# Zero products on TensorE between the pieces of work in the first 40 microseconds of an eight-core transformer kernel

## The chip, the cores and the metric

The kernel runs on all eight cores of one Trainium2 chip. Each core computes on its own: two cores share one of the four sequences, so each core runs the first two layers of the model over its whole sequence and the last two over its half of the queries. No data goes between cores. The metric is device time in microseconds (us) of the slowest core; a kernel's time is the median over several runs.

An engine has its own queue of instructions and takes them in order. TensorE (PE) multiplies, VectorE (DVE), ScalarE (ACT) and GpSimd (POOL) work on elements, SyncE (SP) and at times ACT issue the DMA transfers. Engines wait for each other on semaphores. TensorE's clock has two levels here, 1.2 and 2.4 GHz; the profile shows the granted share, 0.5 or 1.0, as "PEclk".

## The reference

Four layers in a row over x of shape (4, 1024, 128), each with a residual and a LayerNorm around it:

```
x = layernorm(x + L0_attn(x))  # 4 transformer blocks inside: 16 heads of 8, causal with ALiBi, FFN 512, GELU
x = layernorm(x + L0_ffn(x))   # gated ternary FFN, 128 -> 512 -> 512 -> 512 -> 128
x = layernorm(x + L1_attn(x))  # differential attention, 16 heads of 8, no mask
x = layernorm(x + L1_ffn(x))   # switch FFN, 8 experts, 512 wide
```

Inside the first of them, each block starts with what the first 40 us of the kernel do: `xn = layer_norm(x)`, `q, k, v = xn @ Wi.T + bi`, `scores = q k^T / sqrt(8) + mask`, softmax, `attn @ v`.

## The kernel before

**Tiling.** The 1024 positions are 8 tiles of 128 rows. They go through in three blocks of 4, 2 and 2 tiles (`BLOCK_TILES`). A "side" is one block's work between two attentions; the first three sides, 0 to 2, hold only what precedes the first attention: LayerNorm on DVE and POOL, `turn2` (transposes of the normalised tiles `xhat` on PE), a copy to `xnT` on ACT, then on PE `q`, `k` (matmuls with the block's columns moving) and `v` (one matmul for each tile). q and k are then split into three bf16 parts (lines 1621 and 1628 on ACT, 1889 and 1894 on DVE for block 0, 1221 and 1227 on POOL for the others), and each part goes by DMA into the buffers `q_buf` and `k_buf`, from which scores are computed.

**Attention.** A "unit" is four heads of one block; unit 0 to 3 are those of block 0 in layer 0. For each unit, scores are computed twice. First with queries on the partitions (`score`, line 1295, with the mask added by small matmuls of line 1324), only for the row maxima, which DVE takes from PSUM (`maxima`, lines 1749 and 1755). The unit's maxima go on by `found` (DVE, line 1765), `split` (POOL, 1138 and 1140), `turn_max` (a transpose on PE, line 1365), a copy (DVE, 1780) and a DMA of `maxT` into `q_buf`. Then scores come again with keys on the partitions (`turned`, line 1308), ACT takes their exponentials (`probs`, line 1639), and PE multiplies these with the values (`values`, line 1353), in the PSUM bank `PV_BANK`.

**Order.** A planner decides the order of tasks on each engine when the kernel is built. On PE, a task `fill` writes one PSUM bank of scores, or two whose heads lie in different halves of the array's rows (64 rows each); seven banks go round, and a `fill` waits for the bank's last reader and, for `turned`, for the maxima. The loop at the end of PE's program runs `plan.order["PE"]` one task after the other.

**Zero products.** `keep_busy(n)` multiplies a 128 x 128 f32 tile of zeros with itself n times into `PV_BANK`, which nothing reads then. The kernel before calls it twice: 13 of them before all other work, and 3 inside `turn2(0)`, behind the transposes of block 0. An f32 matmul shows as two records in the trace.

Of the kernel before, what the change touches and what calls it, by code (L numbers as in the profile page):

```python
# [74 lines left out]
SWITCH = 0.10  # L75
TABLE = 1.28
RUN = 3
KEEP = 2


# [19 lines left out]
def token_cols(t):  # L100
    return slice((t % 4) * P, (t % 4 + 1) * P)
# [160 lines left out]
class Plan:  # L262
# [23 lines left out]
    def value(self, signal, task):  # L286

        return self.totals_at[signal, task]
# [84 lines left out]
    def issue_tensor(self, can, now):  # L373
        free = sum(b[0] <= now + 1e-9 for b in self.banks_free)
        pick = self.next_fill(can, free)
        starved = self.open["score"] + self.open["turned"] < 2
        if not (pick and (starved or 0 < self.fills < RUN)):
            same = {t for t in can if self.tasks[t]["mode"] == self.mode}
            for task in sorted(can, key=lambda t: (self.tasks[t]["rank"][0] - KEEP * (t in same), self.tasks[t]["rank"][1])):
                d = self.tasks[task]  # L380
# [371 lines left out]
def build(nc, x_in, own_in, layer_wi, layer_wo, layer_f1, layer_f2, layer_cols, layer_rows,  # L752
# [4 lines left out]
    with ctx:  # L757
# [51 lines left out]


        hids = [sb(f"hid{c}", [P, FT, n * P]) for c, (_, n) in enumerate(CHAIN_TILES)]
        q32s, k32s = ([sb(f"{x}32_{c}", [P, n * P]) for c, (_, n) in enumerate(CHAIN_TILES)] for x in "qk")
        q_parts, k_parts = ([sb(f"{x}_part{c}", [P, 3, n * P], BF16) for c, (_, n) in enumerate(CHAIN_TILES)] for x in "qk")
        q32, k32, q_part, k_part = q32s[0], k32s[0], q_parts[0], k_parts[0]

# [39 lines left out]
        def bank(i):  # L855
            return psum[:, i * 512:(i + 1) * 512]
# [46 lines left out]
        plan = make_plan(units, sides)  # L903
# [147 lines left out]
        with nc.Block() as block:  # L1051
# [203 lines left out]
            def _(pe):  # L1255
                pe = Passed(pe)

                def keep_busy(n):

                    for t in range(n):  # L1260
                        nc.tensor.matmul(bank(PV_BANK)[:, token_cols(t)], zeros[:, :], zeros[:, :], start=True, stop=True)

                def into_bank(item):

                    if plan.lodger[item]:
                        pe.wait_ge(*emptied(plan.lodger[item]))
                    return bank_of(item)
# [108 lines left out]
                def turn_tiles(dst, src):  # L1376
                    for t in range(src.stop - src.start if isinstance(src, slice) else src.shape[1]):
                        mm = nc.tensor.transpose(dst[:, token_cols(t)], src[:, t, :], ident[:, :])  # L1378
                    mm.then_inc(C["full"], 1)
# [40 lines left out]
                def turn2(k):  # L1420
                    a = sides[k]
                    dst = into_bank(("turn2", k))
                    if a.project == 0:
                        pe.wait_ge(S0["ident"], 16)
                    pe.wait_ge(C[f"xhat{a.chain}"], value(f"xhat{a.chain}", ("norm", k, "second", a.nt - 1)))
                    turn_tiles(dst, xhat[:, a.own, :])
                    if k == 0:
                        keep_busy(3)

                def project(o):  # L1430
                    def run(k):
# [117 lines left out]
                def expert_out(b, e):  # L1549
                    dst, src = into_bank(("e_out", b, e)), experts_hidden(b, e)  # L1550
                    pe.wait_ge(M["e_gelu"], max(value("e_gelu", ("e_gelu", b, e, f)) for f in range(FT)))
                    for t in range(OWN):
# [4 lines left out]

                does = {"fill": fill, "values": values, "turn_max": turn_max, "turn_out": turn_out, "turn": turn, "proj": proj,
                        "turn_norm": turn_norm, "hidden": hidden_, "ffn2": ffn2, "turn2": turn2, "q": project(0), "k": project(1),
                        "v": project_values, "t_turn": tern_turn, "gate": gates("gate", tw1), "up": gates("up", tw2),  # L1560
                        "h1": layer("h1", th1, lambda h: hidB[h], "mul"), "h2": layer("h2", th2, lambda h: hidA[:, :, tern_cols(h)], "g1"), "w3": w3, "p_turn": turn_projected,
# [2 lines left out]
                pe.wait_ge(S0["memset"], 2)  # L1564
                keep_busy(13)
                pe.wait_ge(S0["memset"], MEMSETS)
                for what, *at in plan.order["PE"]:
                    does[what](*at)

            @block.scalar  # L1570
            def _(e):
# [610 lines left out]
```

## Time and profile before

| | |
|---|---|
| median of 3 runs | 791.46 us (789.33 to 793.33) |
| the profiled execution | 789.03 us |
| its span on the slowest core (core 3) | 787.2 us |
| spans of the eight cores | 782.7 to 787.2 us |
| PE busy | 740.8 us, 94% of the span |
| DVE, ACT, POOL busy | 76%, 70%, 24% |

The profiled execution is 1.8 us longer than the span of its slowest core, and 2.4 us shorter than the median of the runs. Busy time of PE counts matmuls from start to modelled end, so that it includes stretches in which PE could start another matmul.

### The profile page before, as it was taken

To read this page: it belongs to the slowest core of one execution; us is meant where nothing else is said; L and a number is where in the kernel's file an instruction comes from. 1 tells how busy PE (TensorE), PEld (TensorE's weight loads), DVE (VectorE), ACT (ScalarE), POOL (GpSimd) and SP (SyncE) were. 2 spreads that over 40 slices of the span, in tenths; PEclk is the share of its full clock that TensorE was granted. 3 is DMA by queue.
4 is the path that set the end of the run, shared out by engine and by line. 5 is a ranking of instruction groups with operands and counts; after the bars stand their busy time and mean duration, and the time that the engine had idled before them with its cause. 6 is when DMAs were issued, how large, how long until landed. Compare 5 with 4: busy or idle time off the path is not lost.

```text
span 787.2 us, 20027 instructions; the slowest of 8 cores (782.7 to 787.2 us)
## 1 busy us (share of the span) xinstructions
PE 740.8 (94%) x7868; PEld 427.1 (54%) x7868; DVE 597.7 (76%) x1491; ACT 552.1 (70%) x1070; POOL 186.7 (24%) x309
## 2 busy tenths in 40 slices
PE   6799999999999999999999999988999999898996
PEld 5455455655555655546565555543553443334996
DVE  5789999999889988878989889822265779990433
ACT  3267878978887889887888897982341477578542
POOL 2213223414414233322421512130110102320000
PEclk8689999999999999999999999999999998999999
DMA  8445212010102110100210110020111120000000
GB/s 177 103 124 171 67 41 83 23 26 6 42 2 62 30 46 3 29 19 19 73 37 12 36 39 2 9 82 7 54 54 61 55 61 2 2 2 2 1 7 7
DMA packets 38556, 33.04 MB, mean 42 GB/s; under 512 B 6976, under 2 KB 33600, under 8 KB 38208
## 3 DMA queue, kind: packets, MB, share of 16 engines
q1 hardware_dynamic: 37600, 30.97, 14.3%
q8 instruction: 64, 1.05, 0.6%
q10 hardware_dynamic: 864, 0.79, 0.4%
q14 instruction: 28, 0.23, 0.1%
HBM read 16.23 MB, written 0.26 MB: 21 GB/s over the span
## 4 chain that ended last, share of the span: by engine, by line
PE 76%; DVE 10%; ACT 8%; issue 6%; POOL 0%; DMA 0%; POOLq 0%; DVEq 0%; ACTq 0%
PE psum L1353 19%; PE psum L1295 11%; PE psum L1308 10%; PE psum L1476 7%; DVE parts L1755 6%; ACT probs L1639 5%; PE psum L1415 4%; PE psum L1407 4%; PE psum L1324 4%; PE psum L1439 2%; PE psum L1378 2%; PE psum L1545 2%; PE psum L1554 2%; PE psum L1466 1%; PE psum L1394 1%
## 5 line engine op out<-in xcount | busy, mean ns | idle before, releaser
L1639 ACT ACTIVATE probs<-psum 128x512 f32<-128x512 f32 (+1 forms) x736 | 375.5, 587 | 93.7 <-PE psum L1308 51.4
L1755 DVE TENSOR_REDUCE parts<-psum 128x4 f32<-128x512 f32 (+1 forms) x704 | 399.4, 617 | 40.6 <-PE psum L1295 29.3
L1353 PE MATMUL psum<-probs,v_aug 128*18 128x256 f32 (+3 forms) x2816 | 192.2, 386 | 9.1 <-ACT probs L1639 7.5
L1295 PE MATMUL psum<-k_buf,q_buf 64*128 64x512 bf16 (+3 forms) x896 | 195.4, 342 | 4.4 <-DVE parts L1755 2.7
L1308 PE MATMUL psum<-q_buf,k_buf 64*128 64x256 bf16 (+3 forms) x1408 | 187.9, 276 | 4.5 <-DVE parts L1755 2.7
L1324 PE MATMUL psum<-eye,later 64*128 64x128 bf16 (+1 forms) x1280 | 118.4, 209 | 0.0
L1295 PEld LDWEIGHTS psum<-k_buf,q_buf 64*128 64x128 bf16 x896 | 61.6, 95 | 93.0 <-issue 34.0
L1353 PEld LDWEIGHTS psum<-probs,v_aug 128*18 128x18 f32 x2816 | 65.2, 97 | 77.1 <-ACT probs L1639 22.6
L1308 PEld LDWEIGHTS psum<-q_buf,k_buf 64*128 64x128 bf16 x1408 | 72.4, 95 | 53.0 <-issue 18.0
L1324 PEld LDWEIGHTS psum<-eye,later 64*128 64x128 bf16 x1280 | 87.5, 96 | 21.1 <-issue 2.4
L1138 POOL CAST max_bf<-neg_max 128x8 bf16<-128x8 f32 (+1 forms) x60 | 11.8, 197 | 240.7 <-DVE neg_max L1765 219.1
L1174 POOL TENSOR_TENSOR o_rec<-o_sum,minus_one 128x16 f32<-128x16 f32 (+1 forms) x15 | 53.7, 3583 | 46.5 <-DVE o_sum L1790 46.2
L1749 DVE TENSOR_REDUCE parts<-psum 128x4 f32<-128x512 f32 (+1 forms) x96 | 53.2, 591 | 6.3 <-PE psum L1324 6.3
L1721 ACT ACTIVATE k_buf<-psum,eb 128x256 f32<-128x256 f32 x64 | 26.4, 473 | 22.9 <-PE psum L1545 19.5
L1415 PE MATMUL psum<-f,hid 128*128 128x128 f32 x256 | 36.7, 286 | 1.9 <-ACT hid L1596 0.9
L1407 PE MATMUL psum<-xnT,f 128*128 128x256 f32 (+1 forms) x96 | 36.0, 484 | 0.1
L1415 PEld LDWEIGHTS psum<-f,hid 128*128 128x128 f32 x256 | 31.1, 191 | 8.0 <-DVE parts L1755 3.3
L1804 DVE TENSOR_TENSOR x<-xb,psum 128x256 f32<-128x256 f32 (+1 forms) x24 | 12.2, 507 | 30.1 <-PE psum L1415 20.0
L1214 POOL TENSOR_TENSOR rstd<-var_eps,neg_half 128x2 f32<-128x2 f32 (+1 forms) x30 | 24.3, 809 | 34.1 <-DVE var_eps L1832 34.1
L2056 DVE TENSOR_TENSOR xhat<-psum,lrows 128x256 f32<-128x256 f32 x16 | 6.8, 424 | 32.3 <-PE psum L1554 32.3
L1476 PE MATMUL psum<-k_buf,th 128*128 128x512 f32 x64 | 29.0, 598 | 0.2 <-ACT k_buf L1670 0.2
L1590 ACT ACTIVATE hid<-psum,lcols 128x256 f32<-128x256 f32 (+1 forms) x48 | 25.2, 548 | 4.6 <-PE psum L1407 4.2
(171 smaller groups left out, 801.9 us busy)
## 6 DMA issues: line engine op xcount, KB each, us to landing
q_buf<-q_part SPq DMA_DIRECT2D x60, 64.0 KB, 2.0
k_buf<-k_part SPq DMA_DIRECT2D x30, 128.0 KB, 2.3
q_buf<-q_part SPq DMA_DIRECT2D x24, 128.0 KB, 2.8
k_buf<-k_part SPq DMA_DIRECT2D x48, 64.0 KB, 2.0
f<-in_layer_f SPq DMA_DIRECT2D x8, 256.0 KB, 3.9
th<-in_tern_h SPq DMA_DIRECT2D x2, 1024.0 KB, 7.6
f<-in_moe_w SPq DMA_DIRECT2D x8, 256.0 KB, 4.4
th<-in_moe_w SPq DMA_DIRECT2D x8, 256.0 KB, 3.3
```

Source lines behind the costliest of these rows:

```text
L1174: nc.gpsimd.tensor_tensor(o_rec[:, p, 0:nt], sums[:, :, :, HD], minus_one[:, 0:nt, :], ALU.pow).then_inc(A["o_step"], 1)
L1295: mm = nc.tensor.matmul(b[:, col:col + m], queries_of(u)[rows, pair, r * P:(r + 1) * P], k_buf[rows, u.layer % 2, pair, kb * HALF:kb * HAL ...
L1308: mm = nc.tensor.matmul(b[:, col:col + w], k_buf[rows, u.layer % 2, pair, j * P:(j + 1) * P], queries_of(u)[rows, pair, c0:u.W], start=beg ...
L1324: return nc.tensor.matmul(dst, later[rows, turned, part, :], ones, start=False, stop=ends)
L1353: mm = nc.tensor.matmul(bank(PV_BANK)[32 * h:32 * h + SUMS, c0:u.W], v_augs[u.layer % 2][:, j, u.team // 2 * TEAM + h, (HD + 1) * u.part:( ...
L1407: nc.tensor.matmul(dst[:, 0:a.W], f1[:, a.ffn, f * P:(f + 1) * P], turned_of(a), start=True, stop=True)\
L1415: mm = nc.tensor.matmul(dst[:, token_cols(t)], hids[a.chain][:, f, token_cols(t)], f2[:, a.ffn, f, :], start=f == 0, stop=f == FT - 1)
L1476: mm = nc.tensor.matmul(dst, w[:, i, f * P:(f + 1) * P], src(h)[:, i, :], start=i == 0, stop=i == FT - 1)
L1639: nc.scalar.activation(probs[:, at % PROBS, 0:u.seen(i)], b, ACT.Exp).then_inc(A["exp_done"], 1)
L1721: nc.scalar.activation(experts_hidden(b, n)[:, f, :], src, ACT.Gelu_apprx_tanh, bias=eb1[:, n, f:f + 1])\
L1749: taken = nc.vector.tensor_reduce(parts[:, r, h:h + 3:2, c:c + m // P], b[:, 0:2 * m].rearrange("p (h c k) -> p h c k", h=2, k=P), op=ALU. ...
L1755: taken = nc.vector.tensor_reduce(parts[:, r, h, c:c + m // P], b[:, col:col + m].rearrange("p (c k) -> p c k", k=P), op=ALU.max, axis=AX.X)
```

## The change

`turn2(0)` no longer calls `keep_busy(3)` itself. The loop over PE's tasks now calls `keep_busy` behind tasks that stand before the first `values`: 3, 4 and 5 zero products behind `turn2` of side 0, 1 and 2, 14 behind `v` of side 0, and 2 behind every `fill`.

```
+IDLE_ZEROS = {("turn2", 0): 3, ("v", 0): 14, ("turn2", 1): 4, ("turn2", 2): 5}
...
                     turn_tiles(dst, xhat[:, a.own, :])
-                    if k == 0:
-                        keep_busy(3)
...
                 keep_busy(13)
                 pe.wait_ge(S0["memset"], MEMSETS)
-                for what, *at in plan.order["PE"]:
+                first_values = min(i for i, task in enumerate(plan.order["PE"]) if task[0] == "values")
+                for i, (what, *at) in enumerate(plan.order["PE"]):
                     does[what](*at)
+                    if i < first_values:
+                        keep_busy(IDLE_ZEROS.get((what, *at), 2 if what == "fill" else 0))
```

The lines of the kernel move down by three or less. On PE, between `v` of side 0 and the first `fill`, stands before (transposes of line 1378, `q` and `k` of line 1439, `v` of line 1450):

```order
L1450 MATMUL psum<-wi,xnT 128x128 x4
L1378 MATMUL psum<-ident,xhat 128x128 x2
L1439 MATMUL psum<-xnT,wi 128x256 x2
L1450 MATMUL psum<-wi,xnT 128x128 x2
L1378 MATMUL psum<-ident,xhat 128x128 x2
L1439 MATMUL psum<-xnT,wi 128x256 x2
L1450 MATMUL psum<-wi,xnT 128x128 x2
L1295 MATMUL psum<-k_buf,q_buf 128x512 x2
```

and in the changed kernel, where line 1264 is the zero product:

```order
L1451 MATMUL psum<-wi,xnT 128x128 x4
L1264 MATMUL psum<-zeros 128x128 x14
L1381 MATMUL psum<-ident,xhat 128x128 x2
L1264 MATMUL psum<-zeros 128x128 x4
L1440 MATMUL psum<-xnT,wi 128x256 x2
L1451 MATMUL psum<-wi,xnT 128x128 x2
L1381 MATMUL psum<-ident,xhat 128x128 x2
L1264 MATMUL psum<-zeros 128x128 x5
L1440 MATMUL psum<-xnT,wi 128x256 x2
L1451 MATMUL psum<-wi,xnT 128x128 x2
```

The order of the tasks is the same; zeros stand between them. A little later on PE, where the fills of scores begin, before:

```order
L1295 MATMUL psum<-k_buf,q_buf 128x512
L1324 MATMUL psum<-eye,later 128x64 x2
L1295 MATMUL psum<-k_buf,q_buf 128x512
L1324 MATMUL psum<-eye,later 128x64 x2
L1295 MATMUL psum<-k_buf,q_buf 128x384
L1295 MATMUL psum<-k_buf,q_buf 128x128
L1324 MATMUL psum<-eye,later 128x2x64 x2
```

and in the changed kernel:

```order
L1298 MATMUL psum<-k_buf,q_buf 128x512
L1327 MATMUL psum<-eye,later 128x64 x2
L1264 MATMUL psum<-zeros 128x128 x2
L1298 MATMUL psum<-k_buf,q_buf 128x512
L1327 MATMUL psum<-eye,later 128x64 x2
L1264 MATMUL psum<-zeros 128x128 x2
L1298 MATMUL psum<-k_buf,q_buf 128x384
L1298 MATMUL psum<-k_buf,q_buf 128x128
L1327 MATMUL psum<-eye,later 128x2x64 x2
L1264 MATMUL psum<-zeros 128x128 x2
```

Each fill is followed by two zero products. There are 32 fills before the first `values` (35 banks, since three fills write two), 14 of them with 512 columns in one piece and 18 in two pieces, and two `turn_max`. No other engine's order changes.

## Rows read from the trace of the kernel before

**Rows 1.** Windows: stretch, length, busy of PE, PEld, DVE, ACT, POOL, clock, DMA.
```profile
12.20:15.30 3.10, 0.07 (x1) 0.00 (x0) 2.99 (x7) 2.17 (x4) 0.32 (x1) 1.00 0.70 160
15.30:25.50 10.20, 7.57 (x28) 5.55 (x30) 4.04 (x15) 3.30 (x8) 3.28 (x5) 0.50 0.76 171
32.40:46.00 13.60, 11.88 (x100) 6.89 (x102) 11.90 (x31) 5.37 (x10) 3.35 (x8) 0.50 0.49 124
46.61:787.20 740.59, 707.00 (x7643) 404.09 (x7640) 566.78 (x1403) 536.97 (x1042) 175.97 (x273) 0.99 0.12 36
```

**Rows 2.** Timeline of PE to the first fill: start, length, count, idle before.
```profile
1.16 5.02 PE L1261 MATMUL psum<-zeros 128*128 128x128 f32 x26 [1.16 <-POOL minus_one L976]
...
9.42 1.96 PE L1439 MATMUL psum<-xnT,wi 128*128 128x512 f32 x4 [0.36 <-ACT xnT L1590]
11.22 1.05 PE L1450 MATMUL psum<-wi,xnT 128*128 128x128 f32 x8
16.04 0.69 PE L1378 MATMUL psum<-ident,xhat 128*128 128x128 f32 x2 [3.77 <-DVE xhat L1839]
17.38 2.08 PE L1439 MATMUL psum<-xnT,wi 128*128 128x256 f32 x4 [0.66 <-ACT xnT L1590]
19.25 1.06 PE L1450 MATMUL psum<-wi,xnT 128*128 128x128 f32 x4
20.11 0.64 PE L1378 MATMUL psum<-ident,xhat 128*128 128x128 f32 x2
21.97 2.07 PE L1439 MATMUL psum<-xnT,wi 128*128 128x256 f32 x4 [1.23 <-ACT xnT L1590]
...
24.83 0.61 PE L1295 MATMUL psum<-k_buf,q_buf 64*128 64x512 bf16 x2
```

**Rows 3.** Line 1261 from 8 to 9.2 us: count, ns min/median/max, first and last start.
```profile
L1261 PEld LDWEIGHTS psum<-zeros x6: 190/192/192, 8.1 to 8.7; 128*128 128x128 f32 x6
L1261 PE MATMUL psum<-zeros x6: 275/275/275, 8.2 to 8.8; 128*128 128x128 f32 x6
```

**Rows 4.** Timeline of DVE and ACT from 18 to 22 us.
```profile
18.64 0.48 DVE L1865 TENSOR_SCALAR q<-psum,lcols 128x256 f32<-128x256 f32 x1 [0.91 <-PE psum L1439]
19.05 0.59 DVE L1839 TENSOR_SCALAR xhat<-x,mv,rstd 128x128 f32<-128x128 f32 x2
19.50 0.47 ACT L1604 ACTIVATE k<-psum,lcols 128x256 f32<-128x256 f32 x1 [2.17 <-PE psum L1439]
...
20.01 0.54 ACTq L259 DMA_DIRECT2D k_buf<-k_part  x1
...
21.37 0.55 ACT L1590 ACTIVATE xnT<-psum,lcols 128x256 f32<-128x256 f32 x1
```

**Rows 5.** Timeline of PE from the first fills to the first values.
```profile
25.72 0.40 PE L1295 MATMUL psum<-k_buf,q_buf 64*128 64x384 bf16 x4
...
26.05 0.38 PE L1295 MATMUL psum<-k_buf,q_buf 64*128 64x384 bf16 x2
...
29.45 0.39 PE L1295 MATMUL psum<-k_buf,q_buf 64*128 64x512 bf16 x1 [0.22 <-DVE parts L1755]
...
30.11 0.39 PE L1295 MATMUL psum<-k_buf,q_buf 64*128 64x512 bf16 x1 [0.22 <-DVE parts L1755]
...
33.34 0.26 PE L1365 MATMUL psum<-identb,max_bf 128*32 128x128 bf16 x1 [2.07 <-DVE parts L1755]
...
42.69 1.91 PE L1353 MATMUL psum<-probs,v_aug 128*18 128x512 f32 x8
```

**Rows 6.** Timeline of PE where bf16 fills and f32 products meet, at full clock.
```profile
47.38 0.29 PE L1353 MATMUL psum<-probs,v_aug 128*18 128x128 f32 x4
47.60 0.39 PE L1308 MATMUL psum<-q_buf,k_buf 64*128 64x512 bf16 x2
...
48.16 0.38 PE L1308 MATMUL psum<-q_buf,k_buf 64*128 64x512 bf16 x2
...
48.52 0.63 PE L1353 MATMUL psum<-probs,v_aug 128*18 128x256 f32 x8
```

## The prediction

> **What bounds the kernel now.** I read the windows first. From 46.61 us to the end PE is busy 707.00 of 740.59 us at a granted clock of 0.99, ahead of DVE's 566.78 and ACT's 536.98 [rows 1]. That part runs at PE's pace, its tasks keep their order, and the change puts nothing there, so a delay or a gain at 46.61 us should come out at the end nearly whole. The question is what happens before.
>
> There the clock explains the change. PE ends block 0's `v` a little after 12 us and then waits 3.77 us for DVE's `xhat` [rows 2]. In that idle stretch the clock is still at 1.00, and from 15.3 to 25.5 us it is at 0.50, 1.2 GHz; it is at half again from 32.4 to 46.0 us [rows 1], which begins with PE idle for 2.07 us in front of `turn_max` [rows 5]. Between them, when fills come one by one, PE waits 0.22 us before each for DVE to empty a bank, and fills start 0.66 us apart (29.45 and 30.11) [rows 5]: DVE sets the pace there. That zeros lift the clock can be seen at the start: 26 records of line 1261 take 5.02 us from 1.16 us, that is 0.19 us each, though records of the same line take 0.11 us each later (five intervals between starts of 8.2 and 8.8 us) [rows 2, 3]; the first ones ran at half rate.
>
> **The change, part by part.** All records below are at full clock unless I say otherwise.
>
> *One zero product* is two records, 0.11 us apart, so 0.22 us. The 8 records of `v` agree: 1.05 us less a record's own 0.275 makes 0.78 for seven intervals [rows 2, 3].
>
> *14 products behind `v` of side 0* are 3.1 us, from about 12.1 to 15.2 us, and end before the transposes that start at 16.04 us behind DVE [rows 2]. DVE is busy 2.99 of the 3.10 us there [rows 1]; it covers them, and they cost nothing. Were that cover shorter by more than 0.8 us, the rest would delay `turn2(1)`. The 3 behind `turn2(0)` stand where they stood.
>
> *What full clock gives before the first fill.* The `q` and `k` of side 1 take from 17.38 to 19.25 us, 1.87 us; at full clock twice the columns took 9.42 to 11.22, 1.80 us, so they come to 0.90 [rows 2]. `v` takes 0.86 now (19.25 to 20.11), and would take four records, 0.45. The transposes end 0.2 us sooner, and the 4 zeros behind them (0.9 us from 16.3) end at 17.2, when ACT's copy is there; `q` starts at 17.2 instead of 17.38, and `k` ends about 1.2 us sooner. ACT's chain hangs on `k`: its copy out of PSUM (19.50), the two splits behind it, and `xnT` of side 2 at 21.37 [rows 4], so `xnT` can start near 20.2. Its input, `turn2(2)`, follows DVE's `xhat` (19.05), which stands behind `q`'s copy (18.64) [rows 4] and moves with it by 0.8 us, to end near 18.9; the 5 zeros behind it run from 19.2 to 20.4 and are covered by ACT. Then `q`, `k`, `v` of side 2 start at 20.8 instead of 21.97 and take 1.35 instead of 2.86 (21.97 to 24.83) [rows 2]. The first fill starts at about 22.2 instead of 24.83: **-2.6 us**. The last transfer of block 0's keys, issued on ACT's queue at 20.01 behind `k`'s copy [rows 4], moves up with it and should not hold the fill. At the least, if only the shorter `q`, `k`, `v` of side 2 count, it is -1.5.
>
> *Two zero products behind each of 32 fills.* Here nothing moves; 64 products are added. The zeros alone are 32 x 0.45 = 14.3 us. A change of kind costs too. Two fills of 512 columns start at 47.60 and 48.16 with a third between them, 0.28 us a step; from the last to the f32 `values` it is 0.36, so 0.08 for the change. From a 128-column f32 step (0.11) at 47.38 to the next fill at 47.60 it is 0.22, so 0.11 for the change back [rows 6]. A pair of zeros costs 0.45 + 0.19 = 0.64 us, and 32 pairs 20.5 us. These rows change to and from `values`, whose weights are 18 columns wide; zeros have 128. If a weight load of 0.19 us [rows 3] were bare, a pair would be 0.83 less the 0.08 that it replaces, 0.75, and 32 pairs 24.0; if no change cost anything, 14.3. I take 20.5, from the nearest row.
>
> The fills themselves: 14 of 512 columns at 0.28 and 18 in two pieces at 0.33 (25.72 to 26.05 [rows 5]), with two `turn_max` at 0.2 (one is 0.26 long at half clock [rows 5]), are 3.9 + 5.9 + 0.4 = 10.2 us. Before, fills of opposite halves ran side by side; with zeros between them they can't, so each counts in full.
>
> From the first fill to the first `values` PE took 42.69 - 24.83 = 17.9 us. Now it needs 20.5 + 10.2 = 30.7 us, so it is PE that sets the pace here, no longer DVE: **+12.8 us**. A fill every 0.92 to 0.97 us leaves DVE, with its 0.66, to wait about 0.3 us a bank. Behind the zeros on PE's queue stand the next fill, then `turn_max`; DVE's maxima wait for the fills, `found`, `split`, the transfer of `maxT` and the `turned` fills for these, and ACT's exponentials for those. They all have more time than they need.
>
> *From the first `values` to 46.0 us* PE works without a pause at half clock, 3.3 us [rows 1, 5]; at full clock half of that: **-1.7 us**.
>
> Sum: -2.6 + 12.8 - 1.7 = **+8.5 us**. With the bounds, 14.3 for the pairs gives +2.3, and 24.0 with only -1.5 gives +13.1. The profiled execution (789.03) would become 797.5; it lies 2.4 us under the median of 791.46, which becomes **800.0 us**.
>
> **The rivals.** *The zeros lie in waiting time, and the clock is all that counts* (faster). PE did wait in this stretch: 17.9 - 10.2 leaves 7.7 us of room at full clock, 0.24 us a fill. If a pair fitted in there, -2.6 and -1.7 would remain: 787.2 us. For it speaks that PE waits 0.22 us before each single fill [rows 5]; against it, that the zeros alone need 0.45. A pair has to cost less than (7.7 + 4.3) / 32 = 0.375 us for the kernel to be faster at all. 7 in 100.
>
> *Changes between fills and zeros are hidden* (no measurable change). Then a pair is 0.45, and the sum +2.3: 793.8. For it speaks that in a run of zeros a weight load of 0.19 us does not lengthen the step of 0.11 [rows 3]; against it, both changes in [rows 6]. The Trainium skill's page "TensorE: Matmul & The Clock Gate", "Step-by-step: what each phase is for", says that the queue pulls weight loads ahead of matmuls in flight, so that the next tile's weights load while this one runs; by that the sum would be this rival's. The trace agrees within a run of zeros, and not where fills and f32 meet. 8 in 100.
>
> *The zeros don't hold the clock between fills* (slower still, and the change not doing what it says). Then pairs run at 0.21 us a record, 0.85 and more, and the fills twice as long: 32 x 1.1 + 20 - 17.9 = +37, at most 829. Against it: the zeros at the start raised it. If the clock is lost in a part only, it is some us on top of 800. 7 in 100.
>
> **How the numbers follow.** The forecast, with pair costs from 0.55 to 0.75 us, gets 78 in 100. The range of 793.5 to 804.5 takes in the hidden changes (793.8) and the bare weight loads (804.6), and leaves out the fast rival and a lost clock. What a measurement of this kernel tells from no change is about 0.5%, 4 us. Slower by more than that: 77 of the forecast's 78 and the lost clock's 7, 0.84; within it: the hidden changes' 8 and the forecast's last one, 0.09; faster: 0.07.
>
> **What the next profile would show.** The step for the clock is right if PEclk is at full from 5 to beyond 46 us and the first fill starts near 22.2 us. The step for the zeros is right if single fills start 0.92 to 0.97 us apart, `turn_max` comes near 35.5 us (14 fills, 7 of each kind, behind 22.2) and the first `values` near 53 us instead of 42.69, DVE idles behind PE between fills, and from there on everything is late by about 8.5 us. It is wrong if fills are still 0.66 us apart, if the clock falls among the zeros, or if PE after 53 us catches up.

## The result, and the profile after

| | before | changed |
|---|---|---|
| median of 5 runs each | 791.23 us (789.33 to 793.33) | 804.69 us (803.49 to 806.58) |
| the profiled execution | 789.03 us | 803.49 us |
| its spans, eight cores | 782.7 to 787.2 us | 798.7 to 801.7 us |
| first fill, mean of the eight cores | 24.03 us | 22.87 us |
| first `values`, mean | 41.75 us | 56.81 us |
| second `values`, mean | 45.05 us | 59.16 us |

The changed kernel is slower, by a ratio of 1.0178 [1.016, 1.0195]; the medians lie 13.5 us apart. 800.0 us was forecast, with 804.5 as the end of the range: the direction and the places are as forecast, the loss is 13.5 us where 8.5 was forecast. Ratios leave out executions in which the cores of one die ran at a lower clock than the others, so they can stand a little beside the ratio of two medians.

The windows of the changed kernel on its slowest core, 2, answer to [rows 1] (stretch, length, busy of PE, of its weight loads PEld, of DVE, ACT, POOL, clock, DMA share, GB/s):

```profile
15.30:22.90 7.60, 5.77 (x38) 5.02 (x38) 3.85 (x15) 3.30 (x8) 3.30 (x5) 1.00 1.01 205
22.97:56.91 33.94, 33.94 (x255) 24.66 (x255) 19.97 (x44) 5.51 (x11) 3.37 (x8) 1.00 0.27 69
56.91:59.26 2.35, 2.35 (x35) 1.26 (x35) 0.83 (x2) 0.85 (x3) 0.00 (x0) 1.00 0.94 137
59.26:801.70 742.44, 707.72 (x7643) 404.54 (x7640) 567.43 (x1403) 537.28 (x1042) 176.44 (x273) 0.99 0.13 35
```

Read the clock first: 1.00 in the first three stretches, where [rows 1] has 0.50 in two of them. Then the second row, from the first fill to the first `values`: PE is busy in all 33.94 us of it and DVE in 19.97, so PE sets the pace where DVE did. The last row is the rest of the kernel. It takes 742.44 us against 740.59 [rows 1], with the same 7643 matmuls: nothing is won back after the second `values`.

The page's slices of PE and its clock show the same over the whole span:

```profile
PE   8999999999999999999999999988999999898996
...
PEclk9999999999999999999999999999999998999999
```

The timeline of PE on the same core answers to [rows 2, 5] (start, length, count, idle before):

```profile
20.65 1.13 PE L1440 MATMUL psum<-xnT,wi 128*128 128x256 f32 x4 [0.21 <-ACT xnT L1594]
21.62 0.61 PE L1451 MATMUL psum<-wi,xnT 128*128 128x128 f32 x4
22.97 0.39 PE L1298 MATMUL psum<-k_buf,q_buf 64*128 64x512 bf16 x2 [0.74 <-DMA k_buf<-k_part]
...
24.00 0.39 PE L1298 MATMUL psum<-k_buf,q_buf 64*128 64x512 bf16 x1
24.22 0.22 PE L1327 MATMUL psum<-eye,later 64*128 64x64 bf16 x2
24.37 0.71 PE L1264 MATMUL psum<-zeros 128*128 128x128 f32 x4
25.01 0.39 PE L1298 MATMUL psum<-k_buf,q_buf 64*128 64x512 bf16 x1
...
26.03 0.39 PE L1298 MATMUL psum<-k_buf,q_buf 64*128 64x384 bf16 x2
26.26 0.27 PE L1327 MATMUL psum<-eye,later 64*128 64x128 bf16 x2
26.46 0.71 PE L1264 MATMUL psum<-zeros 128*128 128x128 f32 x4
27.11 0.39 PE L1298 MATMUL psum<-k_buf,q_buf 64*128 64x384 bf16 x2
...
37.63 0.23 PE L1368 MATMUL psum<-identb,max_bf 128*32 128x128 bf16 x1
...
56.91 1.05 PE L1356 MATMUL psum<-probs,v_aug 128*18 128x512 f32 x8
```

A fill in one piece starts every 1.01 to 1.02 us (24.00, 25.01), one in two pieces every 1.08 (26.03, 27.11). 0.92 to 0.97 was forecast. The zero products' records say where the 0.1 us lies (ns, least, median, most):

```profile
L1264 PEld LDWEIGHTS psum<-zeros x4: 186/190/192, 23.3 to 23.7; 128*128 128x128 f32 x4
L1264 PE MATMUL psum<-zeros x4: 275/275/377, 23.4 to 23.8; 128*128 128x128 f32 x4
```

In [rows 3] all records of a run of zeros took 275 ns. Behind a fill one of the four takes 377, 102 ns more, and the next starts that much later. With the 0.64 of the forecast that makes a pair 0.74: 1.02 less the 0.28 of a fill in one piece, 1.075 less the 0.33 of one in two. The sum checks: 32 x 0.74 = 23.7, and 10.2 for the fills, is 33.9 us, the length of the stretch on every core.

DVE now waits for PE, as the waits of DVE from 23 to 57 us say (total us, times, longest):

```profile
DVE maxT L1784 <- PE psum L1368: 6.4, 2, 4.2
DVE parts L1759 <- PE psum L1327: 5.6, 14, 1.4
```

That is 0.4 us a bank in the mean of the 14, one of them 1.4, where PE had waited 0.22 for DVE [rows 5].

### The profile page after: what moved, and what is told of

It is laid out like the page before. It is cut to its first block, busy times and chain, and to the rows that moved or that the text cites. A ratio compares the mean times of both kernels' runs of the same rounds, so it can differ in the third digit from the quotient of the medians.

```text
span 801.7 us, 20375 instructions; the slowest of 8 cores (798.7 to 801.7 us)
## 1 busy us (share of the span) xinstructions
PE 762.4 (95%) x8042; PEld 446.6 (56%) x8042; DVE 599.7 (75%) x1491; ACT 552.2 (69%) x1070; POOL 187.2 (23%) x309
## 4 chain that ended last, share of the span: by engine, by line
PE 76%; DVE 8%; ACT 8%; issue 6%; DMA 1%; SPq 1%; POOL 0%; POOLq 0%; DVEq 0%; ACTq 0%
PE psum L1356 18%; PE psum L1298 11%; PE psum L1311 9%; PE psum L1477 7%; ACT probs L1643 5%; DVE parts L1759 5%; PE psum L1418 4%; PE psum L1410 4%; PE psum L1327 4%; PE psum L1264 3%; PE psum L1381 2%; PE psum L1546 2%; PE psum L1440 2%; PE psum L1555 2%; PE psum L1467 1%
## 5 line engine op out<-in xcount | busy, mean ns | idle before, releaser
L1311 PE MATMUL psum<-q_buf,k_buf 64*128 64x256 bf16 (+3 forms) x1408 | 185.9, 274 | 3.9 <-DVE parts L1759 2.0
L1264 PE MATMUL psum<-zeros 128*128 128x128 f32 x206 | 34.5, 306 | 1.2 <-POOL minus_one L979 1.2
L1808 DVE TENSOR_TENSOR x<-xb,psum 128x256 f32<-128x256 f32 (+1 forms) x24 | 12.2, 506 | 30.2 <-PE psum L1418 20.0
L1264 PEld LDWEIGHTS psum<-zeros 128*128 128x128 f32 x206 | 27.9, 205 | 3.7 <-POOL zeros L978 1.2
```

What stands on the lines that cost most here:

```text
L1311: mm = nc.tensor.matmul(b[:, col:col + w], k_buf[rows, u.layer % 2, pair, j * P:(j + 1) * P], queries_of(u)[rows, pair, c0:u.W], start=beg ...
```

## The experiments

The theory after this comparison (A): the zeros behind the fills are the whole loss, as 32 pairs of 0.74 us in a stretch that PE now bounds, and the 0.10 us in a pair is the weight load of 128 f32 columns standing bare behind a fill, which means that no other work hides it. The rivals: the loss comes from elsewhere, from the early zeros (those behind `turn2` and `v`) and the transfers that they push together; or the 0.10 us belongs to any change between fills and other products, whatever its weights. Each edit below is one of the changed kernel.

**early_only: no zeros behind the fills.**

```
-                        keep_busy(IDLE_ZEROS.get((what, *at), 2 if what == "fill" else 0))
+                        keep_busy(IDLE_ZEROS.get((what, *at), 0))
```

> The zero products behind turn2 and v of the first sides stay, those behind the fills are left out. If the fills' zeros are what made the changed kernel 13.5 us slower (theory A), the stretch from the first fill to the first values is DVE's again, 17.4 to 17.9 us, the first fill stays where the changed kernel has it (22.2 to 23.4 us), and the time is 0 to 2.5 us below that of the kernel before: 789 to 791 us. The clock may fall again in front of turn_max. If the early zeros themselves cost something, by delaying turn2 or projections (theory B), it is above the kernel before, 792 or more.

Measured 791.48 us, 0.9981 [0.9964, 0.9998] of before. The loss is gone, and what the early zeros give is about 1.5 us, 0.2 to 2.8 by the interval; the first fill comes 0.7 us sooner than before in the mean of the cores (23.32). The windows of its slowest core, 2, from the first fill to the first `values`:

```profile
24.68:42.30 17.62, 13.62 (x127) 8.31 (x126) 17.52 (x43) 4.99 (x11) 3.37 (x8) 0.67 0.39 99
```

The length is that of before (17.6 to 17.9 us by the core), with DVE busy in all but 0.1 of it; and the clock is lost again (0.67), on every core at some 27 to 31 us. So theory A holds for the whole loss, and the early zeros do not hold the clock beyond the first fills.

**one_zero: one zero product behind a fill instead of two.**

```
+                        keep_busy(IDLE_ZEROS.get((what, *at), 1 if what == "fill" else 0))
```

> As the changed kernel, with one zero product behind each fill in place of two. If a change between fills and f32 zeros has a fixed price, of which a weight load that is not hidden is a part, and a further product costs 0.224 us (theory A), the stretch from the first fill to the first values falls from 33.9 to 26.8 us and the time from 804.7 to 797.5 us. If each product is dearer here than in a run of zeros, 0.37 us (theory B), the stretch falls to 22.1 us and the time to 793 us.

The windows of core 1 for the stretch, and of core 0 for a part of it:

```profile
23.12:49.91 26.79, 26.79 (x191) 17.49 (x191) 19.51 (x44) 5.23 (x11) 3.35 (x8) 1.00 0.33 88
...
26.20:68.00 41.80, 41.80 (x172) 24.74 (x170) 18.04 (x41) 5.58 (x11) 3.35 (x8) 0.50 0.28 74
```

Core 1 shows theory A's 26.8 us: one product less takes 0.22 us from each of 32 cycles. Of the 0.52 that is left in a cycle beside the fill, 0.22 is the other product and 0.30 the changes and the bare load. Core 0 shows something that no theory had: its clock falls to 0.50 at 26.1 us and stays there until 70.5, though PE is busy in all 41.80 us of the second row. The stretch takes 44.4 us there, and this core ends the kernel: span 811.4 against 792.3 to 797.8 on the others. In each of the three executions behind the ratio one core ends like this, at 811.4 to 816.0 us, another one each time. So the time is 817.29 us, 1.0305 [1.0277, 1.0333], above the changed kernel with its two products.

**narrow: the same f32 products with 18 columns of weights instead of 128.**

```
+                def keep_busy_narrow(n):
+                    for t in range(n):
+                        nc.tensor.matmul(bank(PV_BANK)[0:SUMS, token_cols(t)], zeros[:, 0:SUMS], zeros[:, :], start=True, stop=True)
...
+                        keep_busy(IDLE_ZEROS.get((what, *at), 0))
+                        if what == "fill":
+                            keep_busy_narrow(2)
```

> As the changed kernel, but the zero products behind fills load 18 columns of weights, as the values do, in place of 128; they stream the same 128 columns. If it is the load of 128 columns of f32 weights that stands bare behind a fill (theory A), the first record takes 0.11 us again, a pair costs 0.64 us, the stretch from first fill to first values falls from 33.9 to about 30.7 us and the time to 801.4 us. If the change of kind costs this whatever the width (theory B), nothing moves: 33.9 us and 804.7 us.

The timeline of PE on core 0, and the records of the zeros:

```profile
26.12 0.39 PE L1303 MATMUL psum<-k_buf,q_buf 64*128 64x384 bf16 x2
26.35 0.27 PE L1332 MATMUL psum<-eye,later 64*128 64x128 bf16 x2
26.55 0.61 PE L1269 MATMUL psum<-zeros 128*18 128x128 f32 x4
27.09 0.39 PE L1303 MATMUL psum<-k_buf,q_buf 64*128 64x384 bf16 x2
```

```profile
L1269 PEld LDWEIGHTS psum<-zeros x4: 93/98/98, 26.5 to 26.8; 128*18 128x18 f32 x4
L1269 PE MATMUL psum<-zeros x4: 272/272/284, 26.5 to 26.9; 128*18 128x128 f32 x4
```

The load takes 98 ns instead of 190, the longest record 284 instead of 377, and the cycle 0.97 us: exactly the pair of 0.64 that was forecast from `values`, whose weights have 18 columns too. The stretch is 30.2 us (forecast for the changed kernel: 30.7), and the time 801.61 us, 1.0116 [1.0096, 1.0136]. Theory A's load is shown, and the rival that any change costs it is out. (Core 4 of the profiled execution lost its clock from 25.2 to 62.7 us as core 0 did above, behind a wait of 2.63 us before its first fill, and ended at 814.0 us; core 1 had waited 1.79 us and kept it. In the other three executions the last core ended at 798.5 to 800.1.)

**bf16_zeros: the same pair as bf16, on all 128 rows.**

```
+                    zb = zeros[:, 0:P // 2].bitcast(BF16)
+                    for t in range(n):
+                        nc.tensor.matmul(bank(PV_BANK)[:, token_cols(t)], zb, zb, start=True, stop=True)
```

> As the changed kernel, but the two zero products behind each fill are of bf16, the kind of the fills, on all 128 rows of the array. One takes 0.056 us of columns. If the price is that of a change between bf16 and f32 (theory A), a pair costs 0.11 us, PE needs 10.2 + 3.6 = 13.8 us for the stretch, less than DVE's 17.5, and the time is that of the kernel without zeros behind fills, or lower where the clock holds: 787 to 790 us. If a change between 64 and 128 rows of the array costs as much (theory B), a pair is 0.3 to 0.4 us, the stretch 20 to 23 us and the time 791 to 794 us.

```profile
26.43 0.39 PE L1304 MATMUL psum<-k_buf,q_buf 64*128 64x384 bf16 x2
26.66 0.27 PE L1333 MATMUL psum<-eye,later 64*128 64x128 bf16 x2
26.86 0.28 PE L1270 MATMUL psum<-zeros 128*128 128x128 bf16 x2
27.08 0.39 PE L1304 MATMUL psum<-k_buf,q_buf 64*128 64x384 bf16 x2
```

On core 1 the cycle is 0.65 us, a pair 0.32, and the stretch 20.36 us. Theory A's 17.5, DVE's pace, was wrong, and theory B's 20 to 23 us came: a change between products on 64 rows and on 128 costs something even within one type. With 0.11 for the two products (0.06 a step: two records span 0.28, one 0.22) the changes are 0.21, about the 0.19 of the f32 pair with 18 columns. Seven cores had spans of 785.3 to 789.5 us; core 0, at half clock from 25.8 to 59.9 us behind a wait of 1.07 us before its first fill, had 801.0. In each of the other three executions behind the ratio one or two cores, at the lowest clock of the eight, end at 801.0 to 805.5, so that the time is 805.69 us, 1.0162 [1.0131, 1.0193], not theory B's 791 to 794.

**fills_only: the pairs stay, the early zeros go** (but for the three of before).

```
-IDLE_ZEROS = {("turn2", 0): 3, ("v", 0): 14, ("turn2", 1): 4, ("turn2", 2): 5}
+IDLE_ZEROS = {("turn2", 0): 3}
```

> The pairs of zero products behind the fills stay, those behind v and turn2 of sides 1 and 2 are left out. If the two parts are separate (theory A), the first fill is back where the kernel before has it, 23.3 to 24.9 us by the core, the stretch to the first values is 33.9 us on cores whose clock is full there, and the time is 1 to 2 us above the changed kernel's, 805.5 to 807 us. If the early zeros are what keeps the clock, and fills with zeros between them do not bring it back once it has fallen (theory B), as one core of each of three kernels showed, some cores run the whole stretch at half clock, 50 us or more, and the time is 820 us or more.

The windows of core 1, its slowest, before and from the first fill:

```profile
15.00:24.90 9.90, 6.58 (x20) 5.05 (x20) 4.23 (x14) 3.62 (x9) 3.28 (x5) 0.59 0.73 180
24.97:59.79 34.82, 34.82 (x256) 25.13 (x255) 20.55 (x46) 5.52 (x11) 3.36 (x8) 0.97 0.28 69
```

805.45 us, 1.0174 [1.0153, 1.0196]. The half clock stands ahead of the first fill again, on six cores; there it is back 0.2 to 2.1 us behind that fill, and the stretch takes 33.9 to 34.8 us over the cores, 0.3 us more in the mean than with the early zeros. In the one trace of each the early zeros keep their worth: without them the second `values` start 1.7 us later than in the changed kernel (60.83 and 59.16 in the mean). The times don't tell it: +13.8 us of before here and +14.1 in the changed kernel by the ratios, each to within some 1.5 us, where theory A had 1 to 2 us between them. Theory B's 820 us and more, with the clock lost for long, did not come.

**half_rows: three bf16 zeros on 64 rows only.**

```
+                    zb = zeros[HROWS:2 * HROWS, 0:P // 2].bitcast(BF16)
...
+                            keep_half_busy(3)
```

> The early zeros stay; behind each fill stand three bf16 zero products on 64 of the array's rows, which is the fills' own kind and form, in place of two f32 ones on 128. If changes of kind or of the number of rows are what costs (theory A), three of them cost 0.17 us, PE needs 10.2 + 5.4 = 15.6 us, less than DVE's 17.6, and the stretch from first fill to first values is DVE's, 17.6 to 18 us: 788 to 791 us. If every product in between costs some 0.15 us or more (theory B), the stretch is over 24 us and the time 798 us. Whether these products hold the clock is open: it falls by 32 us as without zeros behind fills, or stays.

```profile
22.98 0.38 PE L1304 MATMUL psum<-k_buf,q_buf 64*128 64x512 bf16 x1
22.99 0.38 PE L1270 MATMUL psum<-zeros 64*128 64x128 bf16 x4
...
30.93 0.27 PE L1374 MATMUL psum<-identb,max_bf 128*32 128x128 bf16 x1 [2.07 <-DVE parts L1767]
```

On core 5 four zeros start 0.01 us behind a fill of the other half and run beside it; behind a fill of their own half zeros follow in line. The stretch is 17.4 to 18.2 us over the cores, as before, and PE waits 2.07 us for DVE in front of `turn_max`, as in [rows 5]: 96 zero products that cost nothing where DVE sets the pace. They leave out both parts of the pair's price: the f32 products themselves (0.45 of the 0.74) and the changes of rows and weights (0.29). The clock holds to that wait and then falls, for 3.4 to 6.8 us before 47 us instead of the 20 to 24 us, by the core, between 15 and 47 us in the kernel before; the second `values` start 2.0 us sooner in the mean (43.09). The time is 789.68 us, 0.9987 [0.9971, 1.0003].

**in_waits: bf16 pairs of 128 rows behind the 14 fills ahead of the first `turn_max`, and six f32 products in front of that.**

```
+                        if what == "fill" and i < plan.order["PE"].index(("turn_max", 0)):
+                            keep_busy_bf16(2)
+                            if plan.order["PE"][i + 1] == ("turn_max", 0):
+                                keep_busy(6)
```

> The early zeros stay; behind the 14 fills before turn_max of unit 0 stand two bf16 zero products each, and six f32 ones in front of that turn_max, where PE waited 2.07 us; nothing behind later fills. If zeros cost nothing where PE waits for DVE (theory A), a pair at 0.3 us fits into the 0.38 us that DVE leaves a fill, the stretch from first fill to first values stays at 17.6 to 18.5 us, the clock stays full to 40 us and more on cores where it is full at the first fill, and the time is 786 to 789 us, below the kernel before. If they hold the fills up (theory B), the stretch is 20 us and the time 791 us or more. Where a core's clock falls in front of the first fill, the stretch is at half clock in either case.

The timeline of PE on core 1, in front of `turn_max`:

```profile
30.65 0.28 PE L1270 MATMUL psum<-zeros 128*128 128x128 bf16 x2
30.77 1.56 PE L1264 MATMUL psum<-zeros 128*128 128x128 f32 x12
32.26 0.23 PE L1374 MATMUL psum<-identb,max_bf 128*32 128x128 bf16 x1
```

The six products no longer lie in a wait: PE comes to `turn_max` 10.1 us behind the first fill, where half_rows takes 8.2 (22.70 to 30.93), and nothing is idle ahead of it. The stretch is 19.3 us on every core, and the clock, full from the first fill on, falls on all of them between 36 and 40 us, behind the last zeros. 793.06 us, 1.0015 [0.9995, 1.0035]. Theory B, that they hold the fills up, is nearer.

**half_rows_wait: half_rows with six f32 products in front of the first `turn_max`.**

```
+                            keep_half_busy(3)
+                            if plan.order["PE"][i + 1] == ("turn_max", 0):
+                                keep_busy(6)
```

> As with three bf16 zero products on 64 rows behind each fill, and six f32 ones in front of the first turn_max, where PE then waited 2.07 us and the clock fell at 30 to 33 us. Six are 1.34 us and two changes of kind some 0.3, which fits into the wait. If the wait is what lets the clock fall (theory A), it stays full to 47 us on most cores, the stretch from first fill to first values is 17.5 us in place of 17.4 to 18.2, and the time is 0 to 1 us below that of the kernel without the six: 788 to 790 us. If they delay turn_max by more than 0.1 us (theory B), or DVE sets the stretch whatever the clock, nothing is gained: 790 to 791 us.

```profile
28.91 1.60 PE L1264 MATMUL psum<-zeros 128*128 128x128 f32 x12
31.06 0.22 PE L1374 MATMUL psum<-identb,max_bf 128*32 128x128 bf16 x1 [0.54 <-DVE parts L1769]
```

On core 1 the products fit into the wait and leave 0.54 us of it. The windows of core 1, and of core 4 for a part:

```profile
22.83:47.00 24.17, 21.70 (x343) 15.19 (x343) 23.20 (x56) 10.06 (x21) 5.75 (x12) 1.00 0.53 129
...
36.10:43.14 7.04, 6.52 (x75) 4.94 (x75) 6.41 (x17) 3.38 (x7) 0.42 (x2) 0.69 0.46 107
```

On four cores (0, 1, 2, 5) the clock stays at 1.00 to 47 us, with a stretch of 17.4 us, so there the zeros do what they are there for, at no cost. On the other four it falls between 37 and 39 us, about the second `turn_max`, and the stretch is 19.1 us, longer than before. So theory A's "most cores" is half of them. The time shows no gain: 1.000 [0.997, 1.003], four executions at 791.39 to 792.9 us where four of before took 790.25 to 793.33. The cores that lost the clock reach the second `values` 3.2 us later (45.8 and 42.7 us in the mean) and end at 787.6 to 791.1 us, the others at 783.1 to 787.8. A core can lose it later instead: cores 0 and 1 are alike up to the second `values` (42.64 and 42.56 us), but core 0's clock is at half for 6.8 us from 533.8, where core 1's is for less, and their spans are 787.8 and 783.4. Of all versions only early_only has an interval below 1, and that just (0.9998).

## Why the prediction was wrong in size

By the mean of the eight cores, the change comes to -1.2 (first fill) + 16.2 (first fill to first `values`: 33.9 instead of 17.7) - 0.9 (to the second `values`: 2.35 us instead of 3.29) = +14.1 us, and the mean span grew by 14.2 (786.4 in 42 executions of before, 800.6 in 5 of the changed kernel). The three terms of the forecast are there, each at its place. One was mis-sized on every core; the other two came out on core 3 as forecast, and at about half in the mean. To the forecast's 8.5 this adds 3.2 for the pairs, 1.4 for the first fill, 0.8 for the last stretch, and 0.2 because core 3's stretch before was longer than the mean: 14.1.

**The pairs: "A pair of zeros costs 0.45 + 0.19 = 0.64 us, and 32 pairs 20.5 us ... I take 20.5, from the nearest row".** This step failed, by 32 x 0.10 = 3.2 us. The nearest row was a change to `values`, whose weights have 18 columns; the prediction said so and set 0.75 as the bound with a bare weight load. The measured 0.74 is that bound. The range was to take in this case, which the prediction puts at 804.6, and ends at 804.5. narrow shows that the columns of the weights are what differs: 18 of them give 0.64. The Trainium skill's page "TensorE: Matmul & The Clock Gate", "The mechanism" in its part on packing, says that weight loads overlap matmuls in flight only when the row group differs. Behind a fill on 64 rows, a load for all 128 has rows in common with it, and the trace agrees there in part: of a load of 0.19 us 0.10 stand bare, of narrow's load of 0.10 on the same rows 0.01. It agrees in half_rows, where zeros start 0.01 us behind a fill of the other half. In a run of zeros all rows are the same, and there loads of 0.19 do not lengthen a step of 0.11 [rows 3], so that the measurement is what decides where one must wait. By which of its properties (its rows, or the type that changes) a load is held up, no run separates.

**The first fill: "-2.6 us", and "At the least ... it is -1.5".** Core 3, the slowest of the profiled execution, shows it: 24.83 became 22.28, -2.55. The mean is -1.16, less than the bound, and this step failed too, by 1.4 us. A change's gain on one core is not that of the kernel. The windows of core 0 of the kernel before, for the stretch that [rows 1] shows at 0.50:

```profile
15.30:25.50 10.20, 7.23 (x50) 5.36 (x51) 5.72 (x19) 3.30 (x8) 3.29 (x5) 0.83 0.80 175
```

It had lost much less of its clock, and its first fill came at 23.47 and went to 23.03. The cores at 0.50 to 0.54 there (3, 4 and 5) gained 1.6 to 2.7 us, those at 0.67 to 0.83 gained 0.3 to 0.7: core 3, on which the sum was made, had the most to get back. The rest of the miss is a wait in front of the first fill, 0.61 us in the mean of the eight cores, which none had before. The last stretch repeats the first point: -1.57 on core 3, as forecast (-1.7), and -0.94 in the mean.

**"The last transfer of block 0's keys ... moves up with it and should not hold the fill."** Wrong. In the changed kernel PE waits for it in front of the first fill on seven cores, 0.18 us (core 3) to 1.08 (core 7), and 0.74 in the timeline of core 2 above. On core 3 the transfer is issued at 18.55 us instead of 20.01 [rows 4], but takes 3.6 us to land instead of 2.4, so that it lands only some 0.3 us sooner; on core 7 it takes 4.5. It runs in a stretch in which the DMA engines are full (share 1.01 in the windows of core 2); that this is what slows it, no run separates.

**What held.** The 14, 4 and 5 early zeros cost nothing: `k` and `v` of side 2 run at full rate, and early_only gains 1.5 us. Full clock from 5 us to beyond 46: PEclk shows it on every core of the profiled execution. PE becoming the bound of the stretch, DVE waiting for it, `turn_max` near 35.5 us and the first `values` near 53 (36.93 and 56.21 on core 3; the differences are 14 and 32 times the 0.10 of the pairs), all late from there on.

**The rivals.** That the zeros lie in waiting time asked for a pair under 0.375 us; it is 0.74. Only the pair of bf16_zeros (0.32) is under it, and its stretch is still 2.7 us longer than before, more than the 2.1 us that the clock gave in the mean (1.16 + 0.94): with this gain the bound is (7.5 + 2.1) / 32 = 0.30 us. Hidden changes are out with the 377 ns. The lost clock did not come in the changed kernel, on no core of five executions (its last one ended at 804.8 us), but it came with one zero less, on one core of each execution behind the ratio; so the second product seems to be what kept it; how, no run shows.

**The slowest core.** Its span grew by 14.5 us in the profiled executions (787.2 on core 3, 801.7 on core 2), while core 3's grew by 12.6. Of that, 11.95 stands at its second `values`. The rest comes behind it, where the clock falls again (near 550, 664 and 695 us in the changed kernel), not on every core at the same places; what decides where it falls wasn't tried.

## What to carry to other kernels

Work that only keeps an engine busy is to be priced like any other, at the place where it stands: its rows, type and weight columns against its neighbours', times its count, against the slack that the engine has there (here a pair had to stay under 0.30 us). Price it by a row with the same weights, and where there is none take the bound that a bare load gives. What a lost clock costs is to be read on every core, not on the slowest alone.

## What was unexpected of the hardware

**A busy PE does not always get its clock back.** In one_zero, core 0 waited 1.10 us for a key transfer in front of its first fill at 23.68; from there PE had no pause, and at 26.1 us its clock fell. It stayed at 0.50 for 44 us of fills and zeros without a gap, and was back 2.4 us behind the start of the first `values` (68.06 us). The cores that waited 0.96 us or less went through the same stream at 1.00, and so did core 7 of the changed kernel with 1.08 us of wait and two products in a pair, and core 1 of narrow with 1.79: the wait alone does not decide it. The Trainium skill's page "TensorE: Matmul & The Clock Gate", "What's actually happening", says that the default is the throttled state and that activity releases it. The trace agrees at the kernel's start, where the clock rose among the zeros [rows 2, 3], and differs here, where a PE busy in 41.80 of 41.80 us was not released; the measurement decides. Core 4 of narrow (busy in 37.50 of 37.50 us) and core 0 of bf16_zeros (34.10 of 34.10) stayed at 0.50 in the same way. But in fills_only six cores came to the first fill at 0.50 and were back at 1.00 within 2.1 us, among fills and pairs of f32 zeros. What sets these cases apart, no run shows.

**Products of the fills' own kind can be free.** Three bf16 zeros on 64 rows behind each fill left the stretch, which DVE paces, at 17.4 to 18.2 us; two on 128 rows made it 20.4, two in f32 33.9.
